# Perceiver block: the latents' probabilities of two heads in one transposed tile, and their values held twice

## The edit

The probabilities of a step's two halves j = 0 and 1 lie side by side in one row of 640: context then latents for j = 0, latents then context for j = 1. The latents' 64 columns of both halves so fall into the middle one of five tiles of 128, and the padding goes. After its transpose the latents' probabilities of j = 0 are on partitions 0 to 63 and those of j = 1 on 64 to 127, so their product contracts over 64 rows, and the values have to be on the same partitions: `v_swap` is a copy of `v_lat` with the two partition halves exchanged, made by eight DMAs from SBUF to SBUF. The keys of the two heads of a pair lie in different orders, so each chunk of keys is copied out by two instructions on 64 partitions each, where it took one on 128 partitions for the context and two, for a pair of batches each, for the latents. `p_sb` is double by step where it was double by batch.

```diff
-                kT = sb("kT", [P, HP, B // 2 * PAIR])
+                kT = sb("kT", [P, HP, B * KEYS])
+                v_swap = sb("v_swap", [P, B // 2, INNER])
-                p_sb = sb("p_sb", [P, 2, 2, WIDE])
-                pT = sb("pT", [P, 2, 2, 3, P])
+                p_sb = sb("p_sb", [P, 2, 2 * KEYS])
+                pT = sb("pT", [P, 2, TILES, P])
...
+                for n, (pair, half) in enumerate(((0, 0), (0, 1), (1, 0), (1, 1))):
+                    cols = slice(half * INNER // 2, (half + 1) * INNER // 2)
+                    sp.wait_ge(v_evac, nth("v", at_proj("v", "lat", (pair, half)) + 1))
+                    sp.dma_start(v_swap[0:L, pair, cols], v_lat[L:P, pair, cols]).then_inc(v_swapped[n], 16)
+                    sp.dma_start(v_swap[L:P, pair, cols], v_lat[0:L, pair, cols]).then_inc(v_swapped[n], 16)
...
                 def turn_probs(q):
                     for j in range(2):
                         pe.wait_ge(p_scaled, 2 * q + j + 1)
                         wait(pe, t_evac, 2 * (q - 1) + j + 1)
-                        for k in range(3):
-                            last = pe.transpose(bank[2 + j][:, k * P:(k + 1) * P], p_sb[:, b % 2, j, k * P:(k + 1) * P], ident[:])
+                        tiles = tiles_of(j)
+                        for k in range(tiles.start, tiles.stop):
+                            at = (k - tiles.start) * P
+                            last = pe.transpose(bank[2 + j][:, at:at + P], p_sb[:, q % 2, k * P:(k + 1) * P], ident[:])
                         last.then_inc(t_done, 1)
...
                 def attend(q):
+                    if i % 2 == 0:
+                        pe.wait_ge(v_swapped[b // 2 * 2 + i // 2], 32)
                     for side in range(2):
                         hp = 2 * i + side
-                        for k in range(3):
+                        for k in range(ST + 1):
                             for j in range(2):
                                 at = hp * P + j * DH
-                                last = pe.matmul(o_bank[b % 2][j * DH:(j + 1) * DH, hp * L:(hp + 1) * L], tiles[k][:, at:at + DH],
-                                                 pT[:, q % 2, j, k, side * L:(side + 1) * L], start=(k == 0), stop=(k == 2))
+                                if k < ST:
+                                    rows, v = slice(0, P), v_ctx[:, b % 2, k, :]
+                                else:
+                                    rows, v = slice(j * L, (j + 1) * L), (v_lat, v_swap)[b % 2 ^ j][:, b // 2, :]
+                                tile = ST if k == ST else k + j * (ST + 1)
+                                last = pe.matmul(o_bank[b % 2][j * DH:(j + 1) * DH, hp * L:(hp + 1) * L], v[rows, at:at + DH],
+                                                 pT[rows, q % 2, tile, side * L:(side + 1) * L], start=(k == 0), stop=(k == ST))
...
                 def read_keys(n):
-                    if of == "lat":
-                        for q in range(B // 2):
-                            ins = act.activation(kT[:, 2 * part:2 * part + 2, lat_at(q):lat_at(q) + P],
-                                                 here.rearrange("p (j q m) -> p q j m", j=2, q=B // 2)[:, q, :, :], ACT.Copy)
-                    else:
-                        ins = act.activation(kT[:, 2 * part:2 * part + 2, ctx_at(of):ctx_at(of) + WINDOW],
-                                             here.rearrange("p (j m) -> p j m", j=2), ACT.Copy)
+                    hps = slice(2 * part, 2 * part + 2)
+                    for j in range(2):
+                        rows = slice(j * DH, (j + 1) * DH)
+                        if of == "lat":
+                            to = kT[rows, hps, :].rearrange("p h (b k) -> p h b k", b=B)[:, :, :, 0 if j else WINDOW:L if j else KEYS]
+                            ins = act.activation(to, here[rows, :].rearrange("p (h b m) -> p h b m", h=2, b=B), ACT.Copy)
+                        else:
+                            ins = act.activation(kT[rows, hps, key_at(of, j):key_at(of, j) + WINDOW],
+                                                 here[rows, :].rearrange("p (h m) -> p h m", h=2), ACT.Copy)
                     ins.then_inc(k_evac, 1)
...
                 def exponentials(q):
                     for j in range(2):
                         act.wait_ge(s_evac, 2 * q + j + 1)
-                        wait(act, t_done, 2 * (q - 1) + j + 1)
+                        wait(act, t_done, 2 * (q - 1))
```

More of the change, by code:

```diff
@@ L80, in perceiver_block @@
     PAIR = 2 * KEYS
-    WIDE = 3 * P
+    TILES = 2 * KEYS // P
     QUADS = HP // 2
@@ L85, in key_cols @@
     def key_cols(b):
-        return slice(b // 2 * PAIR + b % 2 * KEYS, b // 2 * PAIR + b % 2 * KEYS + KEYS)
+        return slice(b * KEYS, (b + 1) * KEYS)
     def ctx_at(b):
@@ L92, in lat_at, with key_at, cols_of, tiles_of @@
         return p * PAIR + WINDOW
-    def data_cols(b):
-        return slice(b % 2 * L, b % 2 * L + KEYS)
+    def key_at(b, j):
+        return b * KEYS + j * L
+    def cols_of(j):
+        return slice(j * KEYS, (j + 1) * KEYS)
+    def tiles_of(j):
+        return slice(0, ST) if j == 0 else slice(ST, TILES)
     PROJ = [("k", "lat", g) for g in range(QUADS)] + [("k", 0, 0), ("k", 0, 1)]
@@ L274, in perceiver_block @@
                 keys = sb("keys", [P, B, ST, D])
-                kT = sb("kT", [P, HP, B // 2 * PAIR])
+                kT = sb("kT", [P, HP, B * KEYS])
                 v_ctx = sb("v_ctx", [P, 2, ST, INNER])
                 v_lat = sb("v_lat", [P, B // 2, INNER])
+                v_swap = sb("v_swap", [P, B // 2, INNER])
                 s_sb = sb("s_sb", [P, 2, KEYS])
-                p_sb = sb("p_sb", [P, 2, 2, WIDE])
-                pT = sb("pT", [P, 2, 2, 3, P])
-                neg_mask = sb("neg_mask", [P, B, KEYS], BF16)
+                p_sb = sb("p_sb", [P, 2, 2 * KEYS])
+                pT = sb("pT", [P, 2, TILES, P])
+                neg_mask = sb("neg_mask", [P, B, L + KEYS], BF16)
                 mask_u8 = sb("mask_u8", [P, B, WINDOW], U8)
@@ L379, in perceiver_block @@
         t_done, t_evac, pv_done, attn_ready = sem("t_done"), sem("t_evac"), sem("pv_done"), sem("attn_ready")
+        v_swapped = [sem(f"v_swapped{n}") for n in range(4)]
         full_done, full_act, full_dve, lat_tiles, xn_ready = sem("full_done"), sem("full_act"), sem("full_dve"), sem("lat_tiles"), sem("xn_ready")
@@ L560, in high_keys @@
                     pool.tensor_copy(xT_high[:, :, ctx_at(b):ctx_at(b) + WINDOW], xt[:, b % 2, :, :]).then_inc(xt_high, 1)
[L562 to L568, removed]
+                pool.memset(neg_mask[:, :, 0:L], 0.0)
+                link(pool.memset(neg_mask[:, :, KEYS:L + KEYS], 0.0))
                 for b in range(B):
@@ L574, in short_path @@
                 for b in range(B):
-                    at = b % 2 * L
-                    pool.tensor_scalar(neg_mask[:, b, at:at + WINDOW].rearrange("q (t p) -> q t p", t=ST),
+                    pool.tensor_scalar(neg_mask[:, b, L:KEYS].rearrange("q (t p) -> q t p", t=ST),
                                        mask_u8[:, b, :].rearrange("q (p t) -> q t p", t=ST), MASKED, -MASKED,
@@ L584, in short_path @@
                         pool.wait_ge(recip_ready, 2 * q + j + 1)
-                        here = p_sb[:, b % 2, j, data_cols(b)]
+                        here = p_sb[:, q % 2, cols_of(j)]
                         pool.tensor_scalar(here, here, rrec[:, j:j + 1], None, ALU.mult).then_inc(p_scaled, 1)
@@ L768, in turn_probs @@
                     if q == 0:
-                        pe.wait_ge(pad_ready, 1)
                         pe.wait_ge(xt_affine, 2)
@@ L788, in attend @@
                         pe.wait_ge(attn_ready, b - 1)
-                    tiles = [v_ctx[:, b % 2, k, :] for k in range(ST)]
-                    tiles.insert(0 if b % 2 else ST, v_lat[:, b // 2, :])
+                    if i % 2 == 0:
+                        pe.wait_ge(v_swapped[b // 2 * 2 + i // 2], 32)
                     for side in range(2):
                         hp = 2 * i + side
-                        for k in range(3):
+                        for k in range(ST + 1):
                             for j in range(2):
                                 at = hp * P + j * DH
-                                last = pe.matmul(o_bank[b % 2][j * DH:(j + 1) * DH, hp * L:(hp + 1) * L], tiles[k][:, at:at + DH],
-                                                 pT[:, q % 2, j, k, side * L:(side + 1) * L], start=(k == 0), stop=(k == 2))
+                                if k < ST:
[5 more added lines that the diff above has]
+                                                 pT[rows, q % 2, tile, side * L:(side + 1) * L], start=(k == 0), stop=(k == ST))
                     last.then_inc(pv_done, 1)
@@ L1327, in exponentials @@
                         act.wait_ge(s_evac, 2 * q + j + 1)
-                        wait(act, t_done, 2 * (q - 1) + j + 1)
+                        wait(act, t_done, 2 * (q - 1))
```

(14 more changed lines are left out.)

## The computation

```python
def _L0_xattn_ref(x, latents, mask, g1, b1, g2, b2, Wq, Wkv, Wout):
    xn = layer_norm(x, g1, b1)                 # context, 4 x 1024 x 256
    ln_lat = layer_norm(latents, g2, b2)       # latents, 4 x 64 x 256
    q = ln_lat @ Wq                            # 16 heads of 64
    kv = jnp.concatenate([xn, ln_lat], axis=1) @ Wkv
    k, v = jnp.split(kv, 2, axis=-1)
    q, k, v = (to_heads(q), to_heads(k), to_heads(v))
    weight = jnp.einsum('bhld,bhnd->bhln', q * scale, k * scale)
    full_mask = jnp.concatenate([mask, jnp.ones((b, l), dtype=bool)], axis=1)
    weight = jnp.where(full_mask[:, None, None, :], weight, neg)
    weight = jax.nn.softmax(weight.astype(jnp.float32), axis=-1)
    out = jnp.einsum('bhln,bhnd->bhld', weight, v)
    return out.transpose(0, 2, 1, 3).reshape(b, l, heads * dim_head) @ Wout
```

## Where the time went without the edit

| what | value |
|---|---|
| time, median of 3 runs (lowest to highest) | 244.17 us (243.98 to 245.18) |
| time of the profiled execution | 244.48 us |
| its span | 242.7 us |
| PE busy | 231.8 us (96%) |
| DVE busy | 131.1 us (54%) |
| ACT busy | 115.6 us (48%) |
| POOL busy | 59.1 us (24%) |
| granted TensorE clock, mean | 0.997 |

### Its profile

One profiled execution on the slowest core, in us unless ns is written; L12 is line 12 of the kernel. 1 busy time (PEld: TensorE's weight loads), 2 busy tenths in 40 slices (PEclk: granted clock), 3 DMA queues, 4 the chain that ended last, 5 costly groups with the idle time before them and its releaser, 6 DMA issues.

```text
span 242.7 us, 5239 instructions
## 1 busy us (share of the span) xinstructions
PE 231.8 (96%) x2032; PEld 197.1 (81%) x2032; DVE 131.1 (54%) x348; ACT 115.6 (48%) x262; POOL 59.1 (24%) x94
## 2 busy tenths in 40 slices
PE   7899999999999999999869989999999999999992
PEld 6799866787777777777754568899998999999991
DVE  3798656546444545446234462322447766868672
ACT  0559621343323232331224320855952878878860
POOL 2668454333444242430130001511200000000000
PEclk9999999999999999999999999999999999999998
DMA  5976000000000000009741405080027488988401
GB/s 162 330 252 223 5 4 0 3 0 3 0 3 0 4 0 3 0 11 228 290 155 31 169 5 171 11 310 29 3 86 256 151 265 286 316 294 282 148 3 47
DMA packets 20864, 27.53 MB, mean 113 GB/s; under 512 B 5464, under 2 KB 16480, under 8 KB 20832
## 3 DMA queue, kind: packets, MB, share of 16 engines
q1 hardware_dynamic: 20480, 26.88, 33.8%
q10 hardware_dynamic: 352, 0.22, 0.3%
HBM read 26.84 MB, written 0.26 MB: 112 GB/s over the span
## 4 chain that ended last, share of the span: by engine, by line
PE 87%; DVE 4%; ACT 2%; POOL 2%; issue 2%; DMA 1%; DVEq 0%; SPq 0%
PE bank L746 12%; PE bank L1119 10%; PE bank L737 9%; PE bank L1195 6%; PE bank L796 6%; PE bank L775 5%; PE bank L761 4%; PE bank L1060 3%; PE bank L1087 3%; PE bank L698 3%; PE bank L679 3%; PE bank L1067 3%; PE bank L1094 3%; PE bank L1201 3%; PE bank L969 2%; PE bank L1049 2%
## 5 line engine op out<-in xcount | busy, mean ns | idle before, releaser
L586 POOL TENSOR_SCALAR p_sb<-p_sb,rrec 128x320 f32<-128x320 f32 x30 | 32.2, 1085 | 49.8 <-DVE rrec L1663 49.8
L1330 ACT ACTIVATE p_sb<-s_sb,nmax_s 128x320 f32<-128x320 f32 x32 | 17.7, 555 | 40.4 <-DVE nmax_s L1649 40.4
L1119 PE MATMUL bank<-xg,eW 128*128 128x128 f32 x224 | 26.2, 275 | 0.0
L1119 PEld LDWEIGHTS bank<-xg,eW 128*128 128x128 f32 x224 | 25.6, 192 | 0.3 <-issue 0.3
L1678 DVE COPY v_ctx<-bank 128x512 f32<-128x512 f32 x16 | 11.1, 691 | 21.9 <-PE bank L746 21.9
L1649 DVE CUSTOM_DVE_ANT_0 s_sb<-bank,neg_mask 128x320 f32<-128x320 f32 x32 | 14.4, 488 | 10.5 <-PE bank L761 10.3
L1506 ACT ACTIVATE hT<-bank,vec_cols 128x128 f32<-128x128 f32 x56 | 18.3, 364 | 3.5 <-PE bank L1119 1.6
L1946 DVE TENSOR_TENSOR eW_low<-eW,eW_high 128x2048 fp32r<-128x2048 f32 x7 | 16.0, 2291 | 3.2 <-ACT eW_high L1512 3.2
L737 PE MATMUL bank<-xT_high,Wk_high 128*128 128x256 f32 x80 | 17.7, 302 | 0.0
L1320 ACT ACTIVATE kT<-bank 128x512 f32<-128x512 f32 x16 | 9.5, 600 | 14.8 <-PE bank L737 14.8
L775 PEld LDWEIGHTS bank<-ident,p_sb 128*128 128x128 f32 x96 | 10.3, 140 | 7.5 <-issue 7.4
(11 more groups left out here) (244 smaller groups left out, 484.2 us busy)
## 6 DMA issues: line engine op xcount, KB each, us to landing
eW<-in_L_ffn_W SPq DMA_DIRECT2D x16, 1024.0 KB, 5.5
aW<-in_L_attn_W SPq DMA_DIRECT2D x2, 1024.0 KB, 6.5
Wq<-in_L_xattn_Wq SPq DMA_DIRECT2D x2, 512.0 KB, 6.1
Wk<-in_L_xattn_Wkv SPq DMA_DIRECT2D x2, 512.0 KB, 7.4
keys<-in_ctx SPq DMA_DIRECT2D x4, 256.0 KB, 3.3
Wv<-in_L_xattn_Wkv SPq DMA_DIRECT2D x1, 1024.0 KB, 8.2
Wout<-in_L_xattn_Wout SPq DMA_DIRECT2D x1, 1024.0 KB, 8.7
aWV<-in_L_attn_W_V SPq DMA_DIRECT2D x2, 512.0 KB, 6.4
```

Of the source, the lines that this page charges most:

```text
L586: pool.tensor_scalar(here, here, rrec[:, j:j + 1], None, ALU.mult).then_inc(p_scaled, 1)
L1119: last = pe.matmul(bank[f % 4][:, 0:tokens], eW1[k][:, d, f * P:(f + 1) * P], tokens_in[:, d, :], start=(d == 0), stop=(d == DT - 1))
L1330: act.activation(p_sb[:, b % 2, j, data_cols(b)], s_sb[:, j, :], ACT.Exp, bias=nmax_s[:, j:j + 1], scale=-1.0, accum_out=rsum[:, n:n + 1]) ...
```

## On the chip

The edit cost 3.2% of the run time.

| what | before | after |
|---|---|---|
| time, median (lowest to highest) | 244.42 us (243.98 to 245.18) | 252.20 us (251.90 to 252.37) |
| ratio, 95% interval | | 1.0318 (1.029 to 1.0345) |
| span of the profiled execution | 242.7 us | 250.6 us |
| PE busy | 231.8 us | 238.5 us |
| ACT busy | 115.6 us | 127.3 us |

The account below looks back on a forecast made before the run. TensorE was taken to bound the attention stage, from about 30.5 us to the output projection. Transposes -1.9, longer key reads +1.6 and the exchange stall +0.8 summed to +0.5 us, 244.7 us, range 242.7 to 246.4 us.

Parts of the forecast that it names:

- the latents' shorter contraction: In the attention's value products: the latents' products keep their number and 64 columns, so nothing was counted for contracting over fewer rows.
- this switch: Inside an attention step: a cost of switching between 128-row and 64-row products, the strongest way further up; no size given.
- The transposes: In the attention's steps: one transpose in six dropped, 0.135 us a step over 16 steps, 2.1 us at best, nearer 1.8.
- The reads of projected keys: Ahead of the attention: four longer ScalarE reads in a row push the stage back by 4 x 0.4 = 1.6 us.
- later reads: Reads of projected keys after those ahead of the attention: they fit behind the next projection, with no cost counted.
- The exchanged values: In the attention: they mostly arrive in time, but in the twelfth step they stall TensorE by some 0.8 us.

## Review

### Why the prediction was wrong

**The main cause: changes between 128-row and 64-row products.** The prediction counted nothing for the latents' shorter contraction, because the number of their products and their 64 columns stayed. That step failed. The value products of a step took 0.85 us before and 1.29 us after, 7.3 us over the 16 steps, by far the largest term of the loss of 7.8 us. Four groups of products alternate in a step, context on 128 rows and latents on 64, and each added edge between the two holds TensorE up by 0.15 us. Two runs with one thing altered show it; in these the kernel before took 243.48 us, and times are given as ratios to that, beside the changed kernel's 1.0318. With only the order altered, so that the 64-row products of a step stand together (the latents' then overwrite the context's, at the same number and sizes), the products took 0.99 us and the kernel 247.23 us, 1.0153; inside the group they followed each other as fast as the 128-row ones. With the latents' products over 128 rows again and the rest of the change in place, they took 0.85 us and the kernel 245.16 us, 1.0057. That the cost goes with the number of edges, not with that of the 64-row products, is shown. That it is the array emptying is the likeliest reading of the starts, which wait until the earlier products are nearly done, but no run here shows the array itself. The Trainium skill, TensorEngine Tiling (Array Packing), Key Properties, says that "Changing tiling mode (not just tile) drains the TensorE". The traces agree with it, at 0.15 us an edge.

The prediction named this switch as the way in which the time could come out higher, but gave it no price and left it out of the range. The trace before could have given a warning without a price: TensorE's weight loads stood idle, put down to "issue", for 0.49 us between the 64-row scores and the transposes and for 0.17 us between the transposes and the products. How much of those gaps is the change of shape was not separated. An unpriced cost that is paid three times in each of 16 steps deserved a wider range.

**The transposes.** One transpose in six was dropped, forecast to give back 1.8 to 2.1 us. Measured: 0.11 us a step, 1.8 us. With the latents' products over 128 rows, the reads of keys on 128 partitions and no wait for the exchanged values, the kernel took 241.98 us, 0.993 of the time before (0.9902 to 0.9957), and the attention ended 1.9 us earlier. This step held.

**The reads of projected keys.** The prediction said that two ScalarE instructions on 64 partitions would take longer than those on 128, that four longer reads in a row would push the attention back by 1.6 us, and that later reads would fit behind the next projection. The direction held, the size was too small, and the last part failed: the attention's first value projection started 2.64 us later, at 33.13 us instead of 30.49. A latents' chunk took 1.19 us where 0.70 had been measured before and 1.06 was assumed (0.36 us more, taken as 0.4), so four cost 2.0 us. The assumed 1.06 us was that of two reads of 128 by 512, which overlapped (about 0.58 us each); the two halves did not (0.59 us each). The next read, of the context's first chunk, also doubled; it was mentioned but not added, and the first scores came 2.73 us later (29.18 instead of 26.45). Only 1.91 us of that reached the first exponentials (30.66 instead of 28.75), since VectorE, which masks the scores, had been busy with other work until 28.30 in the kernel before. The other 0.73 us is a later read that did not fit: the one right behind these exponentials doubled too, and the value projection waited for both halves, 1.27 us from the exponentials' end instead of 0.54. With the reads back on 128 partitions and the rest of the change in place, the first value projection started at 30.57 us, and the kernel took 248.96 us, 1.0227 of the time before.

**The exchanged values.** The copy of the latents' values with exchanged halves was forecast to arrive in time but for the twelfth step, where TensorE would wait 0.8 us (its rows give 2.8 - 2.14 = 0.66 us, and the dropped transpose brings the products forward by another 0.135). Measured: one idle stretch of 0.77 us, in that step. The transfer's 2.3 us and one issue's 0.5 us are on the chain there, behind the copy of the values from PSUM. This step held; it was not tried alone.

**The sum.** Products 7.3, later start 2.6, wait for the exchange 0.8, transposes -1.8: 8.9 us at the end of the attention, and 0.2 us for another value projection in the twelfth step that was held up by a doubled read of keys; the chain shows 9.2. About 1.3 us came back later, most of it in a gap ahead of the first transposes of the self-attention's output weights, for which the profile names no releaser. The load of these weights had landed by then: it was issued from 109.74 to 112.93 us before and from 117.78 to 121.12 after, took 8.2 and 8.3 us to land, and the gaps start at 123.34 and 132.54. The gap was shorter than before in all the other runs too (0.25 to 1.2 us against 1.84), the one that ended the attention earlier among them, so it does not follow the lateness and stays unexplained.

### What to carry to other kernels

Where TensorE is the chain, price a rewrite by the pattern of tile shapes as well as by the number of products: a contraction of half the rows saved nothing here, as pairs of 64-column product records followed in 0.06 us with 128 rows and with 64, and each edge between row sizes cost 0.15 us, more than the 0.11 us that a dropped transpose gave. If mixed shapes can't be avoided, group them, and check that the accumulation in PSUM allows that order. A layout that splits a PSUM read by partitions doubled the reader's time where one instruction had done it (0.60 to 1.19 us), and ahead of the stage, where ScalarE had little idle time, most of that went into a later start. Such a read deserves a look wherever a projection waits for it, not only in the row of reads ahead of the stage.

### What the runs showed of the hardware

- An edge between 128-row and 64-row products costs about 0.15 us here, at a granted clock of 0.998 and above; three of them cost 0.44 us, one 0.14 us.
- Two records of 64-row products on opposite halves of the rows, into different partitions of one PSUM bank, start within 0.01 us of each other, and such pairs follow in 0.06 us. With 128 rows the pairs did the same (starts at 84.07 and 84.08, the next at 84.13 and 84.14).
- A read of 64 partitions by 512 from PSUM took ScalarE 592 ns in the median, one of 128 by 512 had taken 598: half the partitions saved nothing. Two of 128 by 512 back to back took 1.06 us together, the two halves 1.19 us.
